# A gated cross-attention and FFN layer: the first quad's stacks by selection products, larger stack transfers, later projections

## What was changed

The first quad's stacks are built on TensorE: a 0/1 matrix `sel` picks 8 partitions of a part for one head and writes them to their rows of the stack, in PSUM, from where ScalarE copies them. The other stacks go in transfers of 12 or 16 heads each, per term, after one save per part. In the start, xT and wq come ahead of x, and the q projection goes ahead of the product that spreads the deviations. The values' projection and the second half's projections and ropes move in among the pairs. The slots of the weight units change, and five units, not six, are multiplied and added on GpSimd.

```diff
-TURN_AT = [1, 3, 5, 7, 7, 9, 10, 10, 12, 13, 13, 15, 15, 16, 17]
-BY_POOL = (3,5,6,8,9,11)
+MAX_AT = [-1, 0, 1, 2, 4, 5, 6, 7, 8, 9, 10, 11, 12, 13, 14]
+FLOOR_AT = [0, 1, 2, 3, 5, 6, 7, 8, 9, 10, 11, 12, 13, 14, 15]
+TURN_AT = [4, 4, 4, 5, 8, 8, 10, 10, 12, 12, 14, 14, 16, 16, 17]
+BY_POOL = (4, 6, 8, 10, 12)
+BY_ACT = ()
+THIRD_AT = (2, 4)
-DOWN_PAIRS = (0, 4, 7, 8)
+DOWN_PAIRS = (1, 4, 6, 7)
...
     # SyncE
             load_projection(wk_sb[:, 0], a["wk"][:, 0], wk_in[0])
-            sp.dma_start(x_sb[:], a["x"].rearrange("(t p) d -> p t d", p=P)).then_inc(x_in, 16)
             sp.dma_start(xT_sb, a["xT"]).then_inc(xT_in, 16)
             load_projection(wq_sb[:, 0], a["wq"][:, 0], wq_in[0])
+            sp.dma_start(x_sb[:], a["x"].rearrange("(t p) d -> p t d", p=P)).then_inc(x_in, 16)
+            load_projection(wv_sb, a["wv"], wv_in)
...
             def save(c, half, part):
-                first = 0 if half else DIRECT
                 sp.wait_ge(split[c][half], WRITTEN[part])
-                for m in range(2):
-                    dst = scratch[c][half, part, first:HALF_QUADS, m].rearrange("g j hh n -> g (j hh) n")
-                    sp.dma_start(dst, parts[c][first * HALF * QUAD:P, half, part, m]).then_inc(saved[c][half][part], 16)
+                sp.dma_start(scratch[c][half, part].rearrange("m p n -> p m n"), parts[c][:, half, part]).then_inc(saved[c][half][part], 16)
 
-            def fan_out(c, quad, part):
-                half, g = divmod(quad, HALF_QUADS)
-                sp.wait_ge(saved[c][half][part], 32)
-                src = scratch[c][half, part, g].rearrange("m j hh n -> (m j) (hh n)")
-                for lo, hi in runs_of(C_TERMS[c], part):
-                    dst = stack[c][lo * HD:hi * HD, quad * QUAD:(quad + 1) * QUAD].rearrange("d hh n -> d (hh n)")
-                    sp.dma_start(dst, src.unsqueeze(0).broadcast_to([hi - lo, HD, QUAD * N])).then_inc(stacked[c][quad], 16)
+            def fan_out(c, half, part):
+                first = 0 if half else SEL_HEADS
+                sp.wait_ge(saved[c][half][part], 16)
+                src = scratch[c][half, part].rearrange("m (j hh) n -> (m j) hh n", hh=HH)[:, first:HH]
+                for term, of in enumerate(C_TERMS[c]):
+                    if of == part:
+                        dst = stack[c][term * HD:(term + 1) * HD, half * HH + first:(half + 1) * HH]
+                        sp.dma_start(dst, src).then_inc(stacked[c][half], 16)
+            for half in range(HALVES):
+                save("k", half, 0)
+                save("k", half, 1)
+                save("k", half, 2)
+                fan_out("k", half, 0)
+                fan_out("k", half, 1)
+                save("q", half, 0)
+                fan_out("k", half, 2)
+                save("q", half, 1)
+                save("q", half, 2)
+                for part in range(PARTS):
+                    fan_out("q", half, part)
+                if half == 0:
+                    sp.wait_ge(max_done, DOWN_PAIRS[0])
+                    load_wout()
...
     # ScalarE: copies of the picked stacks, and the values inside the pairs
+            def place_k(n):
+                act.wait_ge(k_picked, n + 1)
+                nc.scalar.copy(stack["k"][0:ROWS, 2 * n:2 * n + 2], ps[0:ROWS, K_SEL_BANKS[n]].rearrange("p (h n) -> p h n", n=N)).then_inc(k_placed, 1)
...
     # VectorE: build sel, rope k ahead of the statistics of x
+            for c in "kq":
+                nc.vector.memset(sel[c].rearrange("p a m h r -> p (a m h r)"), 0.0).then_inc(sel_cleared, 1)
+            picks = ident_bf[:].rearrange("p (j hh) -> p hh j", hh=HH)[:, 0:SEL_HEADS]
+            for n, c in enumerate("kq"):
+                for term, part in enumerate(C_TERMS[c]):
+                    for m in range(2):
+                        row = term * HD + m * HALF
+                        nc.vector.tensor_copy(sel[c][:, part, m, :, row:row + HALF], picks).then_inc(sel_set, 1)
+            rope("k", 0)
...
     # TensorE
+            def pick(c, head, bank, cols, some, done):
+                for part in some:
+                    for m in range(2):
+                        mm = nc.tensor.matmul(ps[0:ROWS, bank, cols], sel[c][:, part, m, head], parts[c][:, 0, part, m],
+                                              start=(part == 0 and m == 0), stop=(part == PARTS - 1 and m == 1))
...
+            warm(WARMING_Q, W_BANKS[0])
+            pe.wait_ge(xcT_set, 1)
+            pe.wait_ge(wq_in[0], 16)
+            for m in range(2):
+                project("q", 0, wq_sb, xcT, m)
             pe.wait_ge(diag_set, QT)
             for t in range(QT):
                 mm = nc.tensor.matmul(ps[:, RSTD_BANK, t * P:(t + 1) * P], ones[:], diag[:, t], start=True, stop=True)
             mm.then_inc(rstd_full, 1)
-            pe.wait_ge(xcT_set, 1)
-            pe.wait_ge(wq_in[0], 16)
-            project("q", 0, wq_sb, xcT, DK)
-            pe.wait_ge(wk_in[1], 16)
-            project("k", 1, wk_sb, ctx_sb, CK)
-            pe.wait_ge(wq_in[1], 16)
-            project("q", 1, wq_sb, xcT, DK)
-            pe.wait_ge(wv_in, 16)
-            for t in range(QT):
-                for k in range(CK):
-                    mm = nc.tensor.matmul(ps[:, V_BANKS[t]], ctx_sb[:, k, t * P:(t + 1) * P], wv_sb[:, k],
-                                          start=(k == 0), stop=(k == CK - 1))
-                mm.then_inc(v_projected, 1)
+            for head in range(SEL_HEADS):
+                pick("k", head, K_SEL_BANKS[head // 2], slice(head % 2 * N, head % 2 * N + N), range(PARTS), k_picked if head % 2 else None)
+            pe.wait_ge(q_tables_set, 1)
+            for part in range(PARTS):
+                pe.wait_ge(split["q"][0], WRITTEN[part])
+                for head in range(SEL_HEADS):
+                    pick("q", head, Q_SEL_BANKS[head], slice(0, N), range(part, part + 1), q_picked)
...
             for s in range(PAIRS + LAG):
...
+                if s == 0:
+                    pe.wait_ge(wv_in, 16)
+                    pe.wait_ge(q_placed, 2)
+                    for t in range(QT):
+                        project_values(t)
+                if s == 1:
+                    pe.wait_ge(wk_in[1], 16)
+                    for m in range(2):
+                        project("k", 1, wk_sb, ctx_sb, m)
+                if s == 2:
+                    pe.wait_ge(wq_in[1], 16)
+                    pe.wait_ge(v_set, QT)
+                    project("q", 1, wq_sb, xcT, 0)
+                if s == 3:
+                    project("q", 1, wq_sb, xcT, 1)
+                if s == 4:
+                    pe.wait_ge(roped["k"], 4 * HALVES)
+                    project_bias(0)
```

More of the change, by code:

```diff
@@ L111, in runs_of @@
     return runs
[L114 to L118, removed]
 def at(slots, s):
@@ L130, in floors_before, with scaled_before @@
 def floors_before(u):
-    return sum(2 if kind == "gu" else 1 for kind in UNITS[:u])
+    return sum(2 if kind == "gu" and v not in BY_ACT else 1 for v, kind in enumerate(UNITS[:u]))
+def scaled_before(u):
+    return sum(2 if kind == "gu" else 1 for v, kind in enumerate(UNITS[:u]) if v in BY_ACT)
 def multiplied_before(u):
-    return sum(2 if kind == "gu" else 1 for v, kind in enumerate(UNITS[:u]) if v in BY_POOL)
+    return sum(2 if kind == "gu" else 1 for v, kind in enumerate(UNITS[:u]) if v in BY_POOL and v not in BY_ACT)
 def summed_before(u, by_pool):
@@ L154, in rope_rates @@
     freq = np.float32(ROPE_BASE) ** (-np.arange(half, dtype=np.float32) / np.float32(half))
-    pair = np.arange(P) // QUAD % HALF
+    pair = np.arange(P) // HH
     return (freq[pair % half].astype(np.float64) / (2 * np.pi)).astype(np.float32)[:, None]
@@ L291, in flamingo_layer @@
         saved = {c: [[sem(f"{c}_saved{half}{part}") for part in range(PARTS)] for half in range(HALVES)] for c in "qk"}
-        stacked = {c: [sem(f"{c}_stacked{quad}") for quad in range(QUADS)] for c in "qk"}
+        stacked = {c: [sem(f"{c}_stacked{half}") for half in range(HALVES)] for c in "qk"}
+        sel_cleared, sel_set, k_picked, k_placed, q_picked, q_placed = (sem(n) for n in ("sel_cleared", "sel_set", "k_picked", "k_placed", "q_picked", "q_placed"))
+        w_prescaled = sem("w_prescaled")
         s_full, max_done, st_full, exp_done = sem("s_full"), sem("max_done"), sem("st_full"), sem("exp_done")
@@ L417, in load_down, with save @@
                 sp.dma_start(d_rows[n], a["w_down"][n * P:(n + 1) * P, :]).then_inc(d_in[n], 16)
-            def move(c, part, ms):
-                sp.wait_ge(split[c][0], WRITTEN[part])
+            def save(c, half, part):
+                sp.wait_ge(split[c][half], WRITTEN[part])
+                sp.dma_start(scratch[c][half, part].rearrange("m p n -> p m n"), parts[c][:, half, part]).then_inc(saved[c][half][part], 16)
[3 more added lines that the diff above has]
+                src = scratch[c][half, part].rearrange("m (j hh) n -> (m j) hh n", hh=HH)[:, first:HH]
@@ L443, in _ @@
```

(75 more changed lines are left out.)

100 lines of the change are left out of this document (48 added, 52 removed).

## The computation

```python
x = x + tanh(g_xattn) * attention(layernorm(x), ctx)       # Wq, Wkv, Wout, bout
#   q = rope(x @ Wq), k = rope(ctx @ Wk), v = ctx @ Wv
#   softmax(q @ k.T / 4) @ v, then @ Wout + bout
x = x + tanh(g_ffn) * ffn(layernorm(x))                    # 512 -> 1408 -> 512
#   rows of w_gate, w_up, w_down scaled by their maxima and rounded to fp8 (e4m3),
#   activations too; silu(gate) * up, then the down product
```

## The kernel as it stood

| | |
|---|---|
| profiled execution, its own time | 194.3 us |
| span of the profile, slowest core (core 4) | 192.5 us |
| spans of the eight cores | 184.5 to 192.5 us |
| mean granted TensorE clock, core 4 | 0.747 of full |
| busy over the span: PE / DVE / ACT / POOL | 75% / 65% / 42% / 30% |
| PE busy in 19 to 50 us | 23.06 of 31.00 us, clock 0.66 |
| PE busy in 50 to 62 us | 6.54 of 12.00 us, clock 0.50 |
| PE busy in 62 to 90 us | 19.85 of 28.00 us, clock 0.73 |
| PE busy in 90 to 146 us | 52.90 of 56.00 us, clock 0.78 |
| DVE busy in 62 to 90 us | 20.15 of 28.00 us |
| chain that ended last, by engine | PE 42%, SyncE queue 24%, issue 10%, DMA 10%, DVE 8% |
| largest lines of the chain | SyncE queue L433 14% (saves to scratch), L441 7% (reads into the stacks) |
| SyncE queue issues of quad 0's stacks | k 12 from 16.69, q 6 from 27.80, q 6 more by ScalarE from 28.69 us |

### Its profile

One profiled execution on the slowest core, in us unless ns is written; L12 is line 12 of the kernel. 1 busy time (PEld: TensorE's weight loads), 2 busy tenths in 40 slices (PEclk: granted clock), 3 DMA queues, 4 the chain that ended last, 5 costly groups with the idle time before them and its releaser, 6 DMA issues.

```text
span 192.5 us, 3292 instructions; the slowest of 8 cores (184.5 to 192.5 us)
## 1 busy us (share of the span) xinstructions
PE 145.1 (75%) x948; PEld 100.3 (52%) x948; DVE 124.9 (65%) x240; ACT 81.4 (42%) x121; POOL 57.8 (30%) x65
## 2 busy tenths in 40 slices
PE   4672999654059976963999799998996789768583
PEld 4542885134046554832678477665562764228262
DVE  0066164397039599960799999897414974599973
ACT  3033210431307667351478668776631615461310
POOL 3702400320005417382336906300000025433610
PEclk9997598755555688586588888888888568885889
DMA  4994501275372872736259400000000380000002
GB/s 105 258 318 125 159 31 36 76 185 187 82 201 90 238 251 82 236 122 180 88 153 322 184 7 0 2 3 2 0 3 3 101 253 0 0 2 3 0 9 100
DMA packets 11150, 20.21 MB, mean 105 GB/s; under 512 B 1827, under 2 KB 5693, under 8 KB 11134
## 3 DMA queue, kind: packets, MB, share of 16 engines
q1 hardware_dynamic: 8878, 13.75, 23.4%
q0 software_dynamic: 1584, 5.77, 10.0%
q10 hardware_dynamic: 672, 0.50, 1.1%
HBM read 17.70 MB, written 1.91 MB: 102 GB/s over the span
## 4 chain that ended last, share of the span: by engine, by line
PE 42%; SPq 24%; issue 10%; DMA 10%; DVE 8%; ACT 4%; DVEq 0%; ACTq 0%
SPq L433 14%; SPq L441 7%; PE ps L1092 7%; PE ps L1275 6%; PE ps L1209 5%; PE ps L1108 4%; DMA ctx_sb<-in_ctxT 4%; PE ps L1102 4%; DMA q_scratch<-tail_space 4%; PE ps L1181 3%; PE ps L1093 3%; DMA q_stack<-q_scratch 2%; PE ps L1163 2%; SPq L426 2%; PE ps L1165 2%
## 5 line engine op out<-in xcount | busy, mean ns | idle before, releaser
L885 DVE TENSOR_REDUCE negmax<-ps 128x4 bf16<-128x1024 f32 x16 | 19.5, 1220 | 22.7 <-PE ps L1149 22.7
L1093 PE MATMUL ps<-minus_bf,w_step 128*128 128x128 bf16 x132 | 29.7, 253 | 0.0
L654 ACT ACTIVATE pT<-ps 128x1024 f32<-128x1024 f32 x16 | 16.4, 1023 | 24.9 <-PE ps L1165 24.8
L1092 PE MATMUL ps<-ident,gu_rows 128*128 128x128 f32 x88 | 21.8, 339 | 6.0 <-DVE rope_space L813 4.7
L1149 PE MATMUL ps<-k_stack,q_stack 96*128 96x256 bf16 x64 | 12.6, 335 | 14.4 <-DMA q_stack<-q_scratch 10.5
L1102 PE MATMUL ps<-ident 128*128 128x128 f32 x76 | 15.9, 398 | 7.9 <-DVE tail_space L920 2.8
L1092 PEld LDWEIGHTS ps<-ident,gu_rows 128*128 128x128 f32 x88 | 15.5, 176 | 10.0 <-issue 7.3
L1163 PE MATMUL ps<-q_stack,k_stack 96*128 96x256 bf16 x64 | 19.8, 334 | 0.6 <-ACT pT L654 0.4
L1165 PE MATMUL ps<-ident_bf,negmax 128*128 128x128 bf16 x128 | 20.0, 259 | 0.0
L1102 PEld LDWEIGHTS ps<-ident 128*128 128x128 f32 x76 | 15.2, 307 | 9.0 <-issue 9.0
L500 POOL DMA_INDIRECT gu_rows<-in_w_gu,idx_sb x11 | 11.3, 1025 | 23.7 <-DMA q_stack<-tail_space 15.3
(11 more groups left out here) (145 smaller groups left out, 280.3 us busy)
## 6 DMA issues: line engine op xcount, KB each, us to landing
d_rows<-in_w_down SPq DMA_DIRECT2D x2, 704.0 KB, 8.1
rope_space<-in_w_down SPq DMA_DIRECT2D x2, 704.0 KB, 11.4
wq_sb<-in_wq SPq DMA_DIRECT2D x2, 512.0 KB, 10.5
wout_sb<-in_wout SPq DMA_DIRECT2D x1, 1024.0 KB, 12.2
k_stack<-k_scratch SPq DMA_DIRECT2D x28, 32.0 KB
wq_sb<-weight_scales SPq DMA_DIRECT2D x1, 704.0 KB, 6.3
wkv_sb<-weight_scales SPq DMA_DIRECT2D x1, 704.0 KB, 8.2
q_stack<-q_scratch SPq DMA_DIRECT2D x7, 96.0 KB
```

Source lines behind the costliest of these rows:

```text
L654: nc.scalar.activation(pT[:, first:first + 2].rearrange("p h k n -> p (h k n)"), ps[:, T_BANK:T_BANK + 2].rearrange("p h n -> p (h n)"), A ...
L885: nc.vector.tensor_reduce(negmax[:, s % 2].rearrange("p g t -> p (g t)"), ps[:, S_BANK:S_BANK + 2].rearrange("p h (t n) -> p (h t) n", n=N ...
L1092: nc.tensor.matmul(turned, rows[:, src], ident[:], start=True, stop=False, is_transpose=True)
L1093: mm = nc.tensor.matmul(turned, step[:, src], minus_bf[:], start=False, stop=True)
```

## On the chip

The kernel now needs 6.2% less time.

The changed kernel takes 181.29 us (median of four runs, 180.53 to 181.33), the kernel before 194.97 (192.26 to 196.75): ratio 0.938, 95% interval 0.917 to 0.958, that is 13.7 us less. A repetition beside the last experiments, on another chip, gave 177.8 against 193.1, ratio 0.921 (0.882 to 0.961).

The account below looks back on a forecast made before the run. Before about 90 us SyncE's queue of small transfers was taken to bound the kernel, then TensorE. 195.7 - 5.2 (start) - 15.2 (waits) + 10.5 (added work) + 3 (remaining wait) = 188.8, stated as 188.5 us, range 181 to 195.

Parts of the forecast that it names:

- What bounds: Up to about 90 us waits run through the SyncE queue, TensorE idle between heads; 90 to 146 us TensorE busy 52.9.
- Start, -5.2 us: Before first logits: q projection not held by deviations, selection replaces direct transfers; logits near 31 us, 5.2 earlier.
- Waits, 15.2 us down to 3: In the heads: TensorE's waits for rope (4.69) and stacks (6.50, 4.01) mostly go; some 3 us stay.
- Added work, +10.5 us: Second half's q projection (4.07), values (4.38) and k projection (about 2) move into the heads, adding 10.5 us.
- VectorE, "off the path": One more weight unit falls to VectorE, claimed off the path; no time added in the sum.
- Fewer issues: Stack transfers in the heads: 18 issues per half instead of 36 to 44, helping most of TensorE's waits go.
- The strongest way to the other side: Heads wait for complete transfer sets; second-half stacks 12 us late at ninth pair, weight blocks pile up: 200 us; slower 0.07.

Follow-up runs that it names:

- the last experiments: Changed kernel with more row maxima on VectorE, 179.04 us; with more products on TensorE, 177.72; with projections and ropes back ahead of the first logits, 185.96.

## Looking back

### Why the direction of the prediction was right, and why it had half of the gain

The main cause: the stacks of the heads behind the first four land 13.0 us earlier, and nearly all that used to stand around them fits into the time before. TensorE waits for these stacks right up to the third pair's logits in both profiles, until 55.05 us before and 42.02 now; that is 13.0 of the 13.5 us between the profiles. In the rows of the queue that issues them, k is now saved and read before q is ready, no direct transfers stand ahead, and there is one save per part instead of two: from q's third part to the third pair it takes 15.2 us instead of 25.0, and the part itself comes 3.2 us earlier.

That alone gains nothing. The first two pairs must be over by then, which selection does (first logits at 28.45 us instead of 36.18), and VectorE's ropes and weight units must not stand between the pairs. With the values' and the second half's projections and ropes put back, the kernel takes 186.0 us against 177.8, 8.2 more. With the selection taken out as well, the first half's stacks are all there at 45.2 us, but the third and ninth pairs come at 54.5 and 89.8 us, where the kernel before had them (54.8 and 89.6), and the time is that of before (ratio 0.999, 0.982 to 1.016). No run put back the order and number of the saves or the direct transfers alone, so how the earlier landing divides among them is read from the queue's rows and not tested.

The prediction was 188.5 us, in a range of 181 to 195; 181.29 lies at its lower edge. Forecast gain 7.2 us, measured 13.7. Its steps:

- **What bounds.** It said that before 90 us the chain goes through the SyncE queue, with TensorE standing still. Right as a reading: the queue's share fell from 24% to 2% and TensorE's idle time between first and ninth logits from 21.2 to 9.9 us. Incomplete: it had no VectorE in it.
- **Start, -5.2 us.** Mechanism right, size short: -7.7. The q projection runs 4.1 us earlier and the third part of q 3.2 us, and from that part to the logits 1.7 us pass; the prediction had 3.4, for which it gave no row, and the kernel before 6.2.
- **Waits, 15.2 us down to 3.** The wait for the rope (4.69 us) is gone. Too hopeful on the two for stacks: 5.85 and 2.28 us stay, so 15.2 fell to 8.1. The short ones, 6.0 us in all, were left out, and they fell to 1.7. In sum idle time fell by 11.4 us, against 12.2 forecast. The landing of the third pair's stacks was put at 44 us without a row; it was 42.0.
- **Added work, +10.5 us. This step failed.** It added the projections back in full as time on the path. They measure 11.8 us in the pairs (3.67, 2.34, 3.44, 2.34), but TensorE's busy time rose by 4.4 only and the time between the first and ninth logits fell by 7.0. The values and the k projection, 6.0 us, lie in a wait that ends with the stacks: with all the projections put first, the last six reads of those stacks are issued from 33.1 to 35.6 us on three cores read, with them in the pairs from 32.1 to 34.4 over all. The q projection, 5.8 us, fell where VectorE has 28.0 busy of 33.1 us; that TensorE would partly have waited for its maxima there is likely and not tested by itself. One weight unit, 8 blocks, moved behind the ninth pair, where the stretch grew by 1.8 us. And products were shorter at the higher clock (the transposed logits 317 ns against 355 in the mean). What that buys is not shown: idle products in the waits of the kernel before raised the clock up to the third pair from 0.50 to 0.56 over the cores to 0.76 to 0.88 and gained nothing (ratio 1.011, 1.000 to 1.022), but behind it the clock did not rise (0.77 on core 5, 0.79 on core 6 before).
- **VectorE, "off the path".** Wrong for the first pairs. With the projections and ropes put back ahead, TensorE waited 12.5 us for the row maxima, since ropes and weight units stand before them in VectorE's queue. The change gives this engine its first units between 27 and 38 us, in the shadow of the stacks; the sum had no term for that.
- **Fewer issues.** Named with the waits, as a count; what the order in the queue and the missing direct transfers do to the landing had no term. The size of the reads is a lesser matter, and a late one: with 32 KB reads per quad the kernel takes 184.7 us, ratio to before 0.964 instead of 0.938 or 0.921 (the intervals meet); the third pair comes at the same time, but in the second half 24 reads hold the queue 13.2 us instead of 3.0 for 6, and VectorE waits 6 us for w_down's rows behind them. That is the side the Trainium skill, "DMA: Bandwidth & Descriptors", Rules for kernel authors, warns of: "Coalesce into one large transfer; under 64 KB you're paying mostly overhead". The trace agrees: a read of 32 KB held the queue 0.48 to 0.59 us over the cores, one of 128 KB 0.50 to 0.83.
- **The strongest way to the other side**, second-half stacks 12 us late for the ninth pair, did not come: every core waits for them, 1.6 to 7.2 us, but before the change it was 3.3 to 9.3.

Against the forecast, 2.5 us more were won at the start and 0.8 less in the waits, the added work cost 6.1 less, and the dense stretch (+1.8) and the tail (-0.6) had no term: the miss is nearly all in the added work. The main cause, the earlier landing, has no term of its own in the sum either; part of it stands there as shorter waits.

The changed kernel with 7.5 us more on VectorE in the pairs up to the ninth took 179.0 us against 177.8, and with 60 more products on TensorE, 6.5 us of busy time, 177.7: up to there the second half's stacks stand ready last, and each engine has a few microseconds of slack. Open remains the part of the dense stretch behind the ninth pair, and what the five units on GpSimd instead of six are worth: neither was tried. The share of selection in the final time, 2.3 us in one batch and 7 by the traces, has no interval.

### What to carry to other kernels

When work moves into a wait, don't add its duration to the path; ask until when the wait lasts anyway, what ends it, and which engine sets the pace behind it. List for every engine what its queue holds ahead of the result that the others wait for: starting a loop earlier also starts everything that is tied to its slots. Undo the parts of a change in a nested order, and compare where the loop's first, third and ninth turns begin; these times tell parts apart that the total, with its spread over cores, leaves unclear. But read at each what it waited for: two kernels whose third turn starts at the same time (54.8 and 54.5 us here) may wait there for different things, one for stacks and one for VectorE.

### What the runs showed of the hardware

The granted clock of TensorE follows what it does even where nothing of use is done: 23 idle products in 11 us of waits raised it, between the first and third pair, from 0.50 to 0.56 over the cores to 0.76 to 0.88, and the kernel became no faster. A SyncE queue that issues reads is held almost as long by a small one as by a large one: 24 reads of 32 KB took 11.5 to 14.1 us over the cores (0.48 to 0.59 each), 6 of 128 KB took 3.0 to 5.0 us (0.50 to 0.83 each). And the eight cores have the same kind of transfer at different times: the third pair's stacks let the logits start at 37.7 us on one core and at 44.5 on another of one execution, where the first logits lay between 28.1 and 30.3.
